# Pooled row sort: three streamed units on TensorE, 3072 of 4096 keys merged to runs of 256 there, idle keys copied by VectorE

**Profile.** One profiled execution on the slowest core, in us unless ns is written; L12 is line 12 of the kernel. 1 busy time (PEld: TensorE's weight loads), 2 busy tenths in 40 slices (PEclk: granted clock), 3 DMA queues, 4 the chain that ended last, 5 costly groups with the idle time before them and its releaser, 6 DMA issues. The chain is left out here.

```text
span 31065.5 us, 502647 instructions
## 1 busy us (share of the span) xinstructions
PE 25819.6 (83%) x174835; PEld 11774.8 (38%) x175348; DVE 28319.3 (91%) x30866; ACT 20625.8 (66%) x29807; POOL 15210.2 (49%) x9076
## 2 busy tenths in 40 slices
PE   3888888888888888888888888888888888884574
PEld 2555543333333333333333333333333333332573
DVE  6888849999999999999999999999999999998634
ACT  1777766776776776676677677677767767773830
POOL 0000008888888888888888888888100000000710
PEclk8999999999999999999999999999999999997655
DMA  2000000000000000000000000000000000000104
GB/s 92 2 2 2 2 19 4 7 7 7 7 7 7 12 7 7 7 8 6 7 12 7 6 7 7 7 7 7 11 6 7 6 6 6 6 6 10 19 12 134
DMA packets 651194, 392.83 MB, mean 13 GB/s; under 512 B 425132, under 2 KB 604336, under 8 KB 646448
## 3 DMA queue, kind: packets, MB, share of 16 engines
q1 hardware_dynamic: 338034, 311.42, 3.2%
q0 software_dynamic: 290304, 22.40, 1.1%
q10 hardware_dynamic: 20288, 25.70, 0.2%
HBM read 196.49 MB, written 162.34 MB: 12 GB/s over the span
## 5 line engine op out<-in xcount | busy, mean ns | idle before, releaser
L1429 ACT ACTIVATE z<-psum 128x1024 f32<-128x1024 f32 x14208 | 14112.4, 1025 | 4741.4 <-PE psum L1165 3537.6
L1539 POOL DMA_INDIRECT sorted_d<-word_s,place_s x8192 | 14361.2, 1753 | 2646.6 <-issue 2476.8
L1165 PE MATMUL psum<-z,net 64*64 64x512 f32 x103424 | 13524.4, 618 | 2336.9 <-ACT z L1429 2185.3
L1339 DVE TENSOR_TENSOR arena<-arena 128x1536 f32<-128x1536 f32 (+16 forms) x5824 | 11326.3, 1945 | 689.7 <-ACT arena L1424 362.2
L1340 DVE TENSOR_TENSOR arena<-arena 128x1536 f32<-128x1536 f32 (+16 forms) x5824 | 11321.6, 1944 | 0.0
L1165 PEld LDWEIGHTS psum<-z,net 64*64 64x64 f32 x103424 | 3131.2, 133 | 11545.0 <-issue 11519.6
L1709 POOL DMA_INDIRECT arena<-table_d,arena x752 | 775.0, 1031 | 7010.8 <-DVE arena L1633 6804.0
L986 ACT ACTIVATE arena<-cst,arena 128x128 bf16<-128x128 f32 x8320 | 2633.6, 389 | 606.9 <-PE psum L914 510.9
L1533 POOL DMA_DIRECT2D word_s<-words_d x64 | 37.4, 584 | 4805.2 <-issue 4667.2
L1172 PE MATMUL psum<-z,net 64*128 64x512 f32 x8192 | 1902.1, 601 | 177.4 <-ACT z L1429 167.5
L1158 PE MATMUL psum<-rows,arena 128*128 128x256 f32 x8192 | 1847.5, 383 | 141.5 <-ACT arena L1424 70.8
(11 more groups left out here) (219 smaller groups left out, 18763.3 us busy)
## 6 DMA issues: line engine op xcount, KB each, us to landing
sorted_d<-word_s,place_s POOLq DMA_INDIRECT x8192
y_d<-ys SPq DMA_DIRECT2D x256, 256.0 KB
arena<-y_d SPq DMA_DIRECT2D x64, 1024.0 KB, 5.5
arena<-in_x SPq DMA_DIRECT2D x34, 512.0 KB, 5.1
x<-in_x SPq DMA_DIRECT2D x65, 256.0 KB
xnt_d<-arena SPq DMA_DIRECT2D x32, 512.0 KB, 3.1
hk_d<-arena SPq DMA_DIRECT2D x32, 512.0 KB, 4.3
arena<-hk_d SPq DMA_DIRECT2D x4, 4096.0 KB, 14.2
```

The lines of the kernel that those rows point to most:

```text
L1165: last = nc.tensor.matmul(psum[n * HALF:(n + 1) * HALF, 2 * s + r, :], b.net[rr, at:at + HALF], flat[rr, n * BANK:(n + 1) * BANK], start=T ...
L1339: nc.vector.tensor_tensor(hi_out, hi_in, lo_in, ALU.max)
L1429: last = nc.scalar.activation(flat, bank, ACT.Abs)
L1539: pool.indirect_dma_start(out=b.sorted_d[:, :], out_offset=bass.IndirectOffsetOnAxis(ap=place_s[:, s, j:j + 1], axis=0), in_=word_s[:, s, ...
```

**Timings so far.**

| what | before |
|---|---|
| time, median of 3 runs | 31045.23 us (31038.34 to 31052.0) |
| the profiled execution's own time, its span | 31067.15 us, 31065.5 us |
| VectorE (DVE) busy | 28319.3 us, 91% |
| TensorE (PE) busy | 25819.6 us, 83% |
| ScalarE (ACT) busy | 20625.8 us, 66% |
| GpSimd (POOL) busy | 15210.2 us, 49% |
| 4.5 to 29.5 ms: DVE, PE, ACT busy in 25000 us | 24054.83, 21591.06, 17402.98 us |

**Reference program.**

```python
x3 = x.reshape(B, M, F)                                   # B=4, M=4096, F=256
corr = jnp.einsum('bmf,bnf->bmn', x3, x3) / F
s = -jnp.sort(-corr, axis=-1)
ranks = jnp.round(jnp.linspace(1.0, M - 1, NB_POOLS)).astype(jnp.int32)
pooled = jnp.take(s, ranks, axis=-1)
...
x = x + _L0_conv_ref(_ln_c(x))
t = _to_tokens(x)
t = t + _L0_ffn_ref(_ln_t(t), ...)                        # graph attention, top 2 of 4 experts
```

**Patch.** A unit, not a round, is now what a slot runs: three slots, each a stream of units without a break across pairs and across the loop's turns, 10 ticks behind one another. The third slot's `z` lies on columns of the constants that the stage doesn't use, and its PSUM banks are two of the four that the experts had; these now do with two. Six of the eight units of a pair go on to runs of 256. One such unit takes 36 ticks instead of 28: of these, ticks of kind "full" are three instead of none, ticks of kind "tile" 29 instead of 24. A pair takes 2 * 28 + 6 * 36 = 272 ticks of one slot instead of 2 * (36 + 3 * 28) = 240. VectorE's eight stages with p = 128 work on 1024 keys instead of 3072. The ten carries of a pair move from ScalarE to VectorE. The experts' pieces and the standard deviation of a pair are placed by half-ticks counted from the first written runs of the pair after the next; the last two pairs, instead of the last one, compute their experts after the stream. The loads and stores are reordered to match.

```diff
-SLOTS = 2
+SLOTS = 3
...
-MERGED_ROUNDS = 1
-LO = MERGED_ROUNDS * SLOTS * UNIT_GROUPS * WIRES
...
+UNITS = M // WIRES // UNIT_GROUPS
+UNIT_KEYS = UNIT_GROUPS * WIRES
+MERGED_UNITS = 6
+PLAIN_UNITS = UNITS - MERGED_UNITS
+LO = MERGED_UNITS * UNIT_KEYS
+BODY_PAIRS = SLOTS
+PLAIN_TICKS = ticks_of_round(LAST_PLAN, len(SORT_PLAN) + 1)
+MERGED_TICKS = ticks_of_round(MERGE_PLAN, len(SORT_PLAN) + 1 + len(LAST_PLAN))
+BEHIND = 10
...
+        for r in range(BODY_PAIRS):
+            corr = None
+            for u in range(UNITS):
+                if (r * UNITS + u) % SLOTS == slot:
+                    ticks = PLAIN_TICKS if u < PLAIN_UNITS else MERGED_TICKS
+                    corr = len(self.entries) + 1
+                    self.entries += [(r, u, t) for t in range(len(ticks))]
...
+def half_tick(h):
+
+    x, s = divmod(h, SLOTS)
+    n = x - s * BEHIND
+    return s, -(n // BODY), n % BODY
...
-    z = [sb(f"z{s}", [P, UNIT_GROUPS, 2 * P], F32) for s in range(SLOTS)]
+    z = [sb(f"z{s}", [P, UNIT_GROUPS, 2 * P], F32)[:] for s in range(SLOTS - 1)]
+    z.append(b.cst[:, C_KEPT:C_KEPT + UNIT_GROUPS * 2 * P].rearrange("p (n q) -> p n q", n=UNIT_GROUPS))
...
-    ADD_AT, DEV_AT, NORM_AT = 4, 7, 8
-    TURN_TICK, TAB_TICK, EXPERT_TICK, EXPERT_TICKS = 24, 27, 31, 20
-    GELU_AFTER, DOWN_AFTER, OUT_AFTER = 3, 6, 9
+    ADD_AT, NORM_AT = 4, 8
+    DEV_AT, TURN_AT, TABLE_AT, EXPERT_AT, EXPERT_APART = 33, 54, 60, 69, 45
+    GELU_AFTER, DOWN_AFTER, OUT_AFTER = 4, 16, 23
...
+    def wires_done(engine, body, r):
+        for s in range(SLOTS):
+            engine.wait_ge(fe_copied[s], body * BODY + STREAMS[s].after_pair[r])
...
+            def half_ticks(body):
+                for h in range(H_BODY):
+                    s, back, n = half_tick(h)
+                    if not isinstance(body, int) or 0 <= (body - back) * BODY_PAIRS + STREAMS[s].entries[n][0] < PAIRS:
+                        front(body - back, s, n)
+                    for r, back, place in at_half_tick(h):
+                        pair = (body - back) * BODY_PAIRS + (r - 2)
+                        if not isinstance(body, int) or 0 <= pair < PAIRS - 2:
+                            ffn_piece(pair, place)
...
+            def carry(source, target, to, p, which, i, s):
+
+                dve.wait_ge(sorted_, (i * N_FULL + (s + 1)) * 2)
+                nc.vector.tensor_copy(edges_of(target[:, 0:to], p, which),
+                                      edges_of(source[:, 0:to], p, which)).then_inc(carried, 1)
...
+                        for which in range(2):
+                            if h == 0 and k == p >> (which + 1):
+                                f = first_of(p)
+                                carry(keys[f % 2], keys[(f + 1) % 2], whole, p, which, i, f)
...
-                        if tick + 1 == len(FRONT[0]) and s == 0 and not (isinstance(i, int) and i == 0):
-                            act.wait_ge(sorted_, ((i - 1) * N_FULL + FRESH_READ) * 2)
...
+                    if not (isinstance(body, int) and body == 0 and r == 0):
+                        read = 1 if u < PLAIN_UNITS else FIRST_MERGE + 1
+                        act.wait_ge(sorted_, ((pair - 1) * N_FULL + read) * 2)
...
-            def carry(i, p, which):
-
-
-                s = first_of(p)
-                act.wait_ge(sorted_, (i * N_FULL + (s + 1)) * 2)
-                to = 2 * (M - LO) if s < FIRST_MERGE else 2 * M
-                nc.scalar.activation(edges_of(keys[(s + 1) % 2][:, 0:to], p, which),
-                                     edges_of(keys[s % 2][:, 0:to], p, which), ACT.Copy).then_inc(carried, 1)
```

More of the change, by code:

```diff
@@ L59 @@
 LOW_AT = HI_AT + (ECOLS + SUPER) // 2
-C_IDENT, C_RANK, C_ONES, C_IOTA = 0, P, 2 * P, 3 * P
-C_DIAG = 5 * P
+C_IDENT, C_IOTA = 0, P
+C_LIFT = C_IOTA + 2 * P
+C_MEET = C_LIFT + 1
+C_KEPT = C_MEET + 1
+C_RANK, C_ONES = C_KEPT, C_KEPT + P
+C_DIAG = C_ONES + P
 C_FOLD = C_DIAG + 64
@@ new lines, with __init__ @@
+UNIT_KEYS = UNIT_GROUPS * WIRES
[6 more added lines that the diff above has]
+BEHIND = 10
+class Stream:
+    def __init__(self, slot):
+        self.entries, self.after_corr, self.after_pair, self.first_wires = [], [], [], []
+        for r in range(BODY_PAIRS):
[5 more added lines that the diff above has]
+                    self.entries += [(r, u, t) for t in range(len(ticks))]
+            self.after_corr.append(corr)
+            self.after_pair.append(len(self.entries))
@@ new lines, in ticks_of_unit, with found @@
+def ticks_of_unit(u):
+    return PLAIN_TICKS if u < PLAIN_UNITS else MERGED_TICKS
+STREAMS = [Stream(s) for s in range(SLOTS)]
+BODY = len(STREAMS[0].entries)
+assert all(len(x.entries) == BODY for x in STREAMS)
+def half_tick(h):
+    x, s = divmod(h, SLOTS)
+    n = x - s * BEHIND
+    return s, -(n // BODY), n % BODY
+def found(r, u, t):
+    for h in range(SLOTS * (BODY + SLOTS * BEHIND)):
+        s, n = h % SLOTS, h // SLOTS - h % SLOTS * BEHIND
+        if n >= 0 and STREAMS[s].entries[n % BODY] == (r, u, t):
+            return h
@@ new lines @@
+FIRST_WIRES = [found(r, 0, len(PLAIN_TICKS) - 1) for r in range(BODY_PAIRS)]
+LAST_WIRES = [max(found(r, u, len(ticks_of_unit(u)) - 1) for u in range(UNITS)) for r in range(BODY_PAIRS)]
+LAST_CORR = [max(found(r, u, 0) for u in range(UNITS)) for r in range(BODY_PAIRS)]
+NEXT_CORR = [min(found((r + 1) % BODY_PAIRS, u, 0) for u in range(UNITS)) + (r == BODY_PAIRS - 1) * SLOTS * BODY
+             for r in range(BODY_PAIRS)]
+for r in range(BODY_PAIRS):
+    assert LAST_WIRES[r] < FIRST_WIRES[(r + 1) % BODY_PAIRS] + (r == BODY_PAIRS - 1) * SLOTS * BODY
+    assert LAST_CORR[r] < NEXT_CORR[r]
@@ L1064, in of, with at_half_tick @@
         return view[bass.ds(i, 1)].rearrange("o p g d -> (o p) g d")
-    TURNS = 3
-    ALONE_TO = 2 + (PAIRS - 3) % TURNS
+    TURNS = BODY_PAIRS
     assert (PAIRS - 1) % TURNS == 0
-    ADD_AT, DEV_AT, NORM_AT = 4, 7, 8
-    TURN_TICK, TAB_TICK, EXPERT_TICK, EXPERT_TICKS = 24, 27, 31, 20
-    GELU_AFTER, DOWN_AFTER, OUT_AFTER = 3, 6, 9
+    BODIES = PAIRS // TURNS
+    ADD_AT, NORM_AT = 4, 8
+    DEV_AT, TURN_AT, TABLE_AT, EXPERT_AT, EXPERT_APART = 33, 54, 60, 69, 45
+    GELU_AFTER, DOWN_AFTER, OUT_AFTER = 4, 16, 23
     STEPS = 8
[L1075 to L1081, removed]
+    H_BODY = SLOTS * BODY
+    def at_half_tick(h):
+        for r in range(BODY_PAIRS):
+            for back in range(2):
+                place = h + back * H_BODY - FIRST_WIRES[r]
+                if 0 <= place < EXPERT_AT + EXPERTS * EXPERT_APART:
+                    yield r, back, place
+    def wires_done(engine, body, r):
+        for s in range(SLOTS):
+            engine.wait_ge(fe_copied[s], body * BODY + STREAMS[s].after_pair[r])
     with nc.Block() as block:
@@ L1088, in load_rows, with corr_done, load_next, store_y @@
                 sp.dma_start(rows[:], b.xnt_d[:, :, bass.ds(i * (2 * P), 2 * P)]).then_inc(rows_in, 16)
-            def first_stages_done(i):
+            def corr_done(i):
+                body, r = divmod(i, BODY_PAIRS)
                 for s in range(SLOTS):
-                    sp.wait_ge(fe_ready[s], i * PER_PAIR + LAST_FIRST)
-            def stores(i):
+                    sp.wait_ge(fe_ready[s], body * BODY + STREAMS[s].after_corr[r])
+            def load_next(i):
+                if i + 1 < PAIRS:
+                    corr_done(i)
+                    if (i + 1) % PAIRS_OF_IMAGE == 0:
+                        image = (i + 1) // PAIRS_OF_IMAGE
+                        sp.dma_start(b.xnt[:], b.hk_d[:, :, image * M:(image + 1) * M]).then_inc(hk_in, 16)
+                    load_rows(i + 1)
+            def store_y(i, e):
+                sp.wait_ge(y_copied, i * EXPERTS + (e + 1))
+                sp.dma_start(of(y_p[:, :, e], i), ys[:]).then_inc(y_out, 16)
+            def store_rest(i):
                 sp.wait_ge(x2_ready, i + 1)
                 sp.dma_start(of(x2_p, i), x2[:]).then_inc(x2_out, 16)
+                sp.wait_ge(x2_out, (i + 1) * 16)
+                sp.wait_ge(tn_ready, i + 1)
+                sp.dma_start(x2[:], of(x_p, (i + 1) % PAIRS)).then_inc(resid_in, 16)
                 sp.wait_ge(tab_copied, i + 1)
                 sp.dma_start(of(tab_p, i), tab[:]).then_inc(tab_out, 16)
[L1100 to L1107, removed]
             sp.dma_start(b.xnt[:], b.hk_d[:, :, 0:M]).then_inc(hk_in, 16)
@@ L1115, in _ @@
             for i in range(2):
[L1116 to L1131, removed]
+                load_next(i)
+            for i in range(PAIRS):
+                store_rest(i)
+                store_y(i, 0)
+                store_y(i, 1)
+                load_next(i + 2)
+                store_y(i, 2)
+                store_y(i, 3)
             sp.wait_ge(resid_in, 16 * (PAIRS + 1))
@@ L1138, in _, with front @@
         def _(pe):
[L1139 to L1149, removed]
+            def front(body, s, n):
+                r, u, t = STREAMS[s].entries[n]
+                how, at, _ = ticks_of_unit(u)[t]
+                pair = body * BODY_PAIRS + r
```

(197 more changed lines are left out.)

61 lines of the change are left out of this document (13 added, 48 removed).

**Effect.** Faster: a run takes 2.3% less time than it did.

The changed kernel takes 30335.86 us (median of 8 runs, 30333.56 to 30346.84); the kernel before took 31046.02 us beside it. The ratio is 0.9772, 95% interval 0.9761 to 0.9783: 710 us, or 2.3%, faster. The forecast was 30,090 us in a range of 29,600 to 30,850.

A forecast was written before the change was run, and what follows sets the result against it. VectorE was taken to bound the pairs, with TensorE coming level and a pair held at about 359 us. 16 us times 63 pairs, 1,010 us off, less some 50 given back, left 30,090 us, between 29,600 and 30,850.

The forecast's parts named there:

- VectorE bounds the pair, and the stages with p = 128 give back 30 us: VectorE, idle only some 6 of 375 us a pair, sets it; p = 128 stages shrink to a third, 30 us less.
- The copies cost 8 to 11 us: Ten copies added on VectorE, 13,056 columns a pair, were to take 8 to 11 us.
- VectorE then needs 349 us: VectorE's need per pair after the removed work, the added copies and the vanished carry wait: about 349 us.
- TensorE comes level, 345 to 361 us: TensorE, 323 us a pair plus 44 for four more merged units, partly hidden by the third slot: 345 to 361 us.
- what was claimed for it: On TensorE, a third slot fills the 0.3 us idle of a 2.31 us two-slot tick and hides fill between bursts.
- That the times add without any hiding, 382 us a pair: Slower case on TensorE: third slot hides nothing, 323 plus 44 us, switches and waits, 31,500 us; chance of slower 0.12.
- The wait for the deviation, or TensorE's pace, holds the pair at about 359 us: VectorE's normalisation, some 30 us into a pair, waits for ScalarE's deviation, 36 to 43 us after first runs; pair about 359.
- One more pair's experts after the stream give back 50 us: At the kernel's end, one more pair's experts run after the stream, losing some 50 us of the gain.

**Why the prediction was right, and where its sum was off.**

Main cause: VectorE is spared 30.0 us of each pair, because TensorE now merges 3072 of the 4096 keys to runs of 256, and the third slot lets TensorE do that in the time it has. Of these, 8.3 us go back into copies that VectorE now makes itself; its busy time fell by 22.5 us (the two sums, of the instructions' own times, give 21.7; neighbours overlap). Of the 22.5, 11.2 us go into more idle time: 6.0 us a pair before, 17.2 after, of which 15.8 are a new wait for the standard deviation that ScalarE takes for VectorE's normalisation of the pair before. The pair went from 374.2 to 362.9 us; 11.2 us times 63 is 707 of the measured 710 us.

- *VectorE bounds the pair, and the stages with p = 128 give back 30 us.* Right. By the instructions' mean times (four of each of eight widths) the eight stages took 49.8 us a pair and now take 19.8. With two units of eight merged to runs of 256 instead of six, and all else as changed, the kernel took 31283.64 us, 238 us more than before the change: the merge is the gain, not the stream by itself.
- *The copies cost 8 to 11 us.* Right, 8.3. Whether ScalarE could have kept them at less cost was not tried. A copy of 2048 columns took 1.216 us where a compare of 2048 took 2.280. The Trainium skill, VectorE: DVE Perf Modes, The perf-mode tier table, gives the same factor for fp32, 1227 against 2293 ns at 2048 elements; the trace agrees.
- *VectorE then needs 349 us.* Right: 362.9 less the 15.8 of the wait is 347.1, and with the deviation 17 half-ticks earlier (a half-tick is one tick of one slot) and half of each correlation left out the pair took 347.1 us, VectorE busy 99.6%.
- *TensorE comes level, 345 to 361 us.* Right: with the deviation 17 half-ticks earlier TensorE was busy 99.3% and the pair took 357.1 us. The third slot did what was claimed for it: half-ticks of the 64x64 kind follow at 0.91 us instead of 1.16 in the stretches read, and with two slots the kernel took 33233.17 us. That the times add without any hiding, 382 us a pair, was the way to a slower kernel; it came even dearer, 408.2 us, but only when the third slot was taken away. Not all is hidden: in the kernel after, from its start to the next tick's a 64x64 half-tick takes 0.86 us in the median with its own kind behind it (5047 of them between 8 and 20 ms), and 1.02 with an expert's 128x128 products behind it (913). The Trainium skill, TensorEngine Tiling (Array Packing), Key Properties, says that a change of the tiling mode drains TensorE; the trace agrees, with 0.16 us more at such a change.
- *The wait for the deviation, or TensorE's pace, holds the pair at about 359 us.* The mechanism was right, the size was off: this is the term that was mis-sized. The prediction let VectorE's normalisation come 30 us into the pair (measured: 29.0) and the deviation 36 to 43 us after the first written runs (measured: 41.2 in the mean, near the upper end), but it left out that those runs are themselves written some time after VectorE's start: 3.3 us in the mean, 2.5 to 5.1. So the wait is 15.8 us a pair, where the forecast's 359 less 349 had 10, and the pair takes 362.9. With the deviation at 16 half-ticks instead of 33 the kernel took 29964.5 us, 371 us less, and with half of each correlation left out, 13.9 us a pair off TensorE, only 208 us went. So in the changed kernel the wait binds before TensorE does, but TensorE is close behind: with the deviation early the pair fell by 5.8 us only and then stood at TensorE's 357.1.
- *One more pair's experts after the stream give back 50 us.* Wrong, nothing to be seen: the last pair's normalisation ends 708 us earlier than before the change, and from there to the last expert's output it is 48.6 us before and 47.9 after. VectorE is still sorting the last pair when the added experts run: their last output is written at 27618.3 us, the last normalisation ends at 27888.8, and TensorE is idle from 27.7 to 27.8 ms while VectorE is 99.9% busy.

Together, the gain was 710 us where 956 were forecast: 16 us a pair less 50 at the end, against 11.2 and nothing.

**What to carry to other kernels.**

When work is taken from the engine that bounds a loop, look at what it waits for early in its turn: an instruction of another engine, placed by that engine's own count, does not move forward with it. Here one small ScalarE instruction, 203 ns long (1.28 us more for its table load), cost 371 us: placed 17 half-ticks earlier, it made the gain 1,080 us instead of 710. And an engine that is busy 98% of a stage is not thereby its bound: taking 13.9 us a pair off TensorE gave 3.5 us, and 10.0 us only when that instruction had been moved as well.

**What the runs showed of the hardware that was not expected.**

GpSimd's indirect DMA instructions became slower, 2.264 us in the mean where they took 1.753, though their median stayed at 1.830. Before and after the change:

```profile
L1539 POOL DMA_INDIRECT sorted_d<-word_s,place_s x8192 | 14361.2, 1753 | 2646.6 <-issue 2476.8
L1584 POOL DMA_INDIRECT sorted_d<-word_s,place_s x8192 | 18549.9, 2264 | 2643.6 <-issue 2475.4
```

A few last very long: 41 of the 8192 took over 10 us, 4534 us together (13 and 499 us before); all the others took 14,016 us (13,863 before). The longest took 146.1 us, against 75.5 before. One of them in the kernel after:

```profile
9075.53 0.97 POOL L1584 DMA_INDIRECT sorted_d<-word_s,place_s  x1 [0.30 <-issue]
9076.81 145.40 POOL L1584 DMA_INDIRECT sorted_d<-word_s,place_s  x1 [0.30 <-issue]
```

It begins as VectorE goes on from its wait and ends 145 us later, over compares that follow each other without a gap, with copies of 1.2 us or less among them. The Trainium skill, SBUF — State Buffer, SBUF: two separate sides, has a fp32 copy on VectorE keep GpSimd from writing its descriptors while it runs; the stretch measured is a hundred times as long as one copy, and the measurement decides. With two slots, the same copies and VectorE idle 16% of the time, the mean over the whole run was 1.856 us, but the long ones were still there: 30 over 10 us, 2326 us together, the longest 145.4. The scatter lasts some 44 pairs there and some 59 in the changed kernel, so about 0.7 a pair in both. Before the change, without copies and with VectorE busy 98%, they came less than half as often, 13 in some 46 pairs. That points to the copies more than to VectorE's lack of idle time, but every run with the copies also differs from the kernel before in other things, and which of copies and dense compares holds GpSimd was not tried by itself. It cost nothing that shows here: the scatter ended at 26.1 ms instead of 21.9, and the pairs end near 27.9.
